# Eight layers in one kernel: the values of differential attention in rounded products with its opening on separate banks, and the experts' first output weights ahead of the weighting

### Which function is being tuned?

```python
# both expert layers, for each expert e (8 golden, 32 top-8); weight(e) comes from a router
h = silu(x @ gate[e]) * (x @ up[e]);  out += (h @ down[e]) * weight(e)

# differential attention: 16 heads, dh = 64
q = (x @ Wq).reshape(b, s, h, 2, dh)
k = (x @ Wk).reshape(b, s, h, 2, dh)
v = (x @ Wv).reshape(b, s, h, 2 * dh)
...
attn1 = jax.nn.softmax(score1, axis=-1)
attn2 = jax.nn.softmax(score2, axis=-1)
lam = jnp.exp(jnp.sum(lambda_q1 * lambda_k1)) - jnp.exp(jnp.sum(lambda_q2 * lambda_k2)) + LAMBDA_INIT
out = jnp.einsum('bhst,bhtd->bhsd', attn1 - lam * attn2, vh)
```

### What does the change do?

Experts: ACT's and POOL's splits of the down weights of chunks 0 and 1 (`down_high`, `down_low`) move ahead; on POOL they stand before all weighting. Top-8 experts: the first two groups of weights are loaded during the closing of the layer before, and DVE's `normalised()` stands ahead of the first chunk. The closing ahead of differential attention writes no `x_feat` (`whole=False`); its memory holds the values, `v_tok`. There, v becomes a job over both heads of a pair and two token tiles, in rounded products; POOL splits the weights (`split_v`); two v jobs stand in the opening and 30 in the turns, 29 of them where the 29 of before stood and one in the last turn. Unit numbering within a pair changes: the head alternates first, then the batch. The opening's k and q of units 0 and 1 go to banks 4 to 7.

```diff
-    SHAPES = {"w_router": ([32, D], F32)}
-    SEMS = ("small_loaded",)
+    EG, F = 4, 96
+    SHAPES = {"w_router": ([32, D], F32), "w_nat": ([P, 2, 2, DC, 4 * 96], F32)}
+    SEMS = ("small_loaded", "w_loaded0", "w_loaded1")
+    def load_group(self, sp, g, slot):
+        for k, n in enumerate(("w1", "v1")):
+            dram = self.env.src[f"L1_ffn_{n}"].rearrange("e (c p) f -> p c e f", p=P)
+            for c in range(DC):
+                sp.dma_start(self.t["w_nat"][:, slot, k, c].rearrange("p (e f) -> p e f", f=self.F),
+                             dram[:, c, bass.ts(g, self.EG), :]).then_inc(self.sem[f"w_loaded{slot}"], 16)
     def load(self, sp):
         sp.dma_start(self.t["w_router"][:], self.env.src["L1_ffn_wg"]).then_inc(self.sem["small_loaded"], 16)
+        for g in range(2):
+            self.load_group(sp, g, g)
...
             if self.started(k, 2):
                 self.hidden_high(act, k - 2, q - 2)
-                self.down_high(act, k - 2, q - 2, down_w)
+                if not (isinstance(k, int) and k < 4):
+                    self.down_high(act, k - 2, q - 2, down_w)
...
-            if self.started(k, 2):
+            if self.started(k, 4):
                 self.down_low(pool, k - 2, q - 2, down_w)
+        for k in range(2):
+            self.down_low(pool, k, k, down_w)
         self.turns(pool, turn)
         for k in (self.chunks - 2, self.chunks - 1):
...
                     act.wait_ge(down_loaded, 16)
+                    for early in range(2):
+                        ge.down_high(act, early, early, down_chunk)
                     act.wait_ge(merged, 6)
...
-                ge.vector_program(dve, between)
+                normalised()
+                ge.vector_program(dve, between, clear=False)
...
-        finish_layer(nc, env, "fin5", HC, hidden, down_t, out=env.out if env.last == 6 else None)
+        finish_layer(nc, env, "fin5", HC, hidden, down_t, out=env.out if env.last == 6 else None, whole=False)
...
+            lam_in = [ctx_tok[:, NT - 1, HEADS - 2 + i // 2, (i % 2) * DH:(i % 2 + 1) * DH] for i in range(4)]
+            lam_prod = ctx_tok[:, NT - 1, HEADS - 3].rearrange("p (i d) -> p i d", d=DH)
...
+            wv_hi, wv_lo = (at.sb(f"wv_{n}", [P, DC, 2 * HD], F32R) for n in ("hi", "lo"))
+            raw_v = lambda c: w[:, :, 2, c, :]
...
-            v_tok = at.sb("v_tok", [P, 2, NT, HD])
+            v_tok = env.x_feat[:].rearrange("p h (t e) -> p h t e", e=HD)
...
+            k_bank = lambda unit: bank[4 + 2 * unit] if isinstance(unit, int) and unit < 2 else bank[7]
+            q_bank = lambda unit: bank[5 + 2 * unit] if isinstance(unit, int) and unit < 2 else bank[7]
+            v_bank = lambda job: bank[4 + job] if isinstance(job, int) and job < 2 else bank[7]
...
-                        sp.wait_ge(proj_made, i * (4 * PROJ) + (slot + 1) * 2 * PROJ)
+                        sp.wait_ge(q_made, i * TURN + (slot + 3))
+                        sp.wait_ge(v_split, i * DC + DC)
                         pre.load_head(sp, i * 2 + (slot + 2), slot)
...
+                def split_v(pair):
+                    both = lambda a, c: a[:, c].rearrange("p (h e) -> p h e", h=2)
+                    for c in range(DC):
+                        nc.gpsimd.tensor_tensor(both(wv_hi, c), raw_v(c), pre.t["zeros"][:].to_broadcast([P, 2, HD]),
+                                                ALU.add).then_inc(v_rounded, 1)
+                    for c in range(DC):
+                        pool.wait_ge(v_rounded, pair * DC + (c + 1))
+                        nc.gpsimd.tensor_tensor(both(wv_lo, c), raw_v(c), both(wv_hi, c).bitcast(F32), ALU.subtract).then_inc(v_split, 1)
+                split_v(0)
                 with pool.Fori(0, PAIRS - 1) as i:
                     for slot in range(2):
-                        pool.wait_ge(proj_made, i * (4 * PROJ) + (slot + 1) * 2 * PROJ)
+                        pool.wait_ge(q_made, i * TURN + (slot + 3))
                         pre.split_head(pool, i * 2 + (slot + 2), slot, i * 48 + 96)
+                    pool.wait_ge(v_made, i * TURN + TURN)
+                    pool.wait_ge(mixed_made, i * TURN + (TURN - 1))
+                    split_v(i + 1)
...
-                    slot, half = (u // 2) % 2, u % 2
-                    cols = slice(half * HALF, (half + 1) * HALF)
-                    if j == 0 and (not isinstance(unit, int) or unit):
+                def project_kq(unit, u, j, out):
+                    slot, b = u % 2, u // 2 % 2
+                    cols = slice(b * HALF, (b + 1) * HALF)
+                    for c in range(DC):
+                        last = product3(nc, out, (w_hi[:, slot, j, c], w_lo[:, slot, j, c]),
+                                        (env.x_hi[:, c, cols], env.x_lo[:, c, cols]), start=c == 0, stop=c == DC - 1)
+                    return last
+                def project_k(unit, u):
+                    if not isinstance(unit, int) or unit > 2:
                         pe.wait_ge(q_low_made, unit)
-                    elif j == 1:
-                        pe.wait_ge(k_low_made, unit + 1)
-                    elif j == 2:
-                        pe.wait_ge(v_read, unit + 1)
-                    if j != 1:
+                    project_kq(unit, u, 0, k_bank(unit)).then_inc(k_made, 1)
+                def project_q(unit, u):
+                    project_kq(unit, u, 1, q_bank(unit)).then_inc(q_made, 1)
+                def project_v(job, m):
+                    for k in range(2):
+                        t = 2 * m + k
                         for c in range(DC):
-                            last = product3(nc, bank[7], (w_hi[:, slot, j // 2, c], w_lo[:, slot, j // 2, c]),
-                                            (env.x_hi[:, c, cols], env.x_lo[:, c, cols]), start=c == 0, stop=c == DC - 1)
-                    else:
-                        for k in range(4):
-                            t = 4 * half + k
-                            for c in range(DC):
-                                last = nc.tensor.matmul(bank[7][:, k * P:(k + 1) * P], x_feat[:, c, t * P:(t + 1) * P],
-                                                        w[:, slot, 2, c, :], start=c == 0, stop=c == DC - 1)
-                    last.then_inc(proj_made, 1)
+                            last = product3(nc, v_bank(job)[:, k * D:(k + 1) * D],
+                                            (env.x_hi[:, c, t * P:(t + 1) * P], env.x_lo[:, c, t * P:(t + 1) * P]),
+                                            (wv_hi[:, c], wv_lo[:, c]), start=c == 0, stop=c == DC - 1)
+                    last.then_inc(v_made, 1)
...
                         if projecting:
-                            if u % 2 == 1:
-                                pe.wait_ge(w_split, i * 2 + ((u + 3) // 2 + 1))
-                            project(unit + 3, u + 3, 0)
+                            if u == 1 or u == 2:
+                                pe.wait_ge(w_split, i * 2 + (u + 2))
+                            project_k(unit + 3, u + 3)
                         context(unit, u, (0, 1))
-                        if projecting:
-                            if u % 2 == 1:
-                                pe.wait_ge(w_loaded[(u + 3) // 2 % 2], i * 48 + 96)
-                            project(unit + 3, u + 3, 1)
+                        if projecting or last and u == 1:
+                            if projecting:
+                                pe.wait_ge(k_low_made, unit + 4)
+                            else:
+                                pe.wait_ge(q_low_made, PAIRS * TURN)
+                            if u == 2:
+                                pe.wait_ge(v_split, i * DC + 2 * DC)
+                            project_v(unit + 2, (u + 2) % TURN)
                         if not (last and u >= 2):
                             score_pair(unit + 2, u % 2, 0)
                             score_pair(unit + 2, u % 2, 1)
                         if projecting:
-                            project(unit + 3, u + 3, 2)
-                pe.wait_ge(w_loaded[0], 48)
+                            pe.wait_ge(v_read, unit + 3)
+                            project_q(unit + 3, u + 3)
                 pe.wait_ge(w_split, 1)
-                for unit in range(2):
-                    for j in range(PROJ):
-                        project(unit, unit, j)
-                for qt in range(QT):
+                project_k(0, 0)
+                project_q(0, 0)
+                pe.wait_ge(w_split, 2)
+                project_k(1, 1)
+                project_q(1, 1)
+                for qt in range(2):
                     score_pair(0, 0, qt)
-                pe.wait_ge(w_split, 2)
-                project(2, 2, 0)
+                pe.wait_ge(v_split, DC)
+                for job in range(2):
+                    project_v(job, job)
+                for qt in range(2, QT):
+                    score_pair(0, 0, qt)
+                pe.wait_ge(q_low_made, 2)
+                project_k(2, 2)
```

(18 more changed lines are left out.)

87 lines of the change are left out of this document (36 added, 51 removed).

### Where does the old version spend its time?

The page is one execution under the profiler, slowest core; times in us unless marked ns, Lnnn a source line. Parts: engine busy times, 40 slices in busy tenths (PEclk is TensorE's granted clock), DMA queues, the critical chain, the costliest instruction groups (busy, mean ns, idle before and its releaser), DMA issues. The chain is left out here.

```text
span 1733.6 us, 28089 instructions
## 1 busy us (share of the span) xinstructions
PE 1569.3 (91%) x9914; PEld 1297.7 (75%) x9914; DVE 1059.9 (61%) x2033; ACT 879.3 (51%) x1964; POOL 467.5 (27%) x527
## 2 busy tenths in 40 slices
PE   7789989999999889998788789789999999997987
PEld 6568868788789778886466467568888888876966
DVE  2664446566575444444577632367878788786965
ACT  3343335565564333333567444256666666665634
POOL 0044534254252055453735041010101001001300
PEclk9799999999999889998899988789999999998999
DMA  4141101000000643310445020100000000001000
GB/s 121 35 130 50 49 24 45 19 0 18 0 1 1 184 118 98 97 49 1 67 56 64 11 75 1 52 19 10 19 9 18 18 9 18 9 1 51 2 1 25
DMA packets 76101, 68.24 MB, mean 39 GB/s; under 512 B 32176, under 2 KB 67208, under 8 KB 76016
## 3 DMA queue, kind: packets, MB, share of 16 engines
q1 hardware_dynamic: 71312, 62.73, 13.6%
q0 software_dynamic: 4704, 4.40, 2.1%
HBM read 56.46 MB, written 1.21 MB: 33 GB/s over the span
## 5 line engine op out<-in xcount | busy, mean ns | idle before, releaser
L2384 ACT ACTIVATE diff_att_probs<-psum,diff_att_neg_max 128x512 f32<-128x512 f32 x256 | 174.7, 696 | 27.5 <-DVE diff_att_neg_max L2446 27.5
L2446 DVE TENSOR_REDUCE diff_att_neg_max<-psum 128x2 f32<-128x1024 f32 x128 | 153.3, 1219 | 24.6 <-PE psum L2284 24.6
L1285 POOL TENSOR_TENSOR gqa_att_probs<-gqa_att_probs,gqa_att_inv_sum 128x128 f32<-128x128 f32 (+3 forms) x128 | 88.3, 721 | 161.6 <-DVE gqa_att_inv_sum L1419 161.6
L2305 PE MATMUL psum<-diff_att_v_tok,diff_att_mixed_t 128*128 128x128 f32 x1024 | 126.4, 277 | 0.8 <-ACT diff_att_mixed_t L2390 0.8
L2305 PEld LDWEIGHTS psum<-diff_att_v_tok,diff_att_mixed_t 128*128 128x128 f32 x1024 | 123.3, 194 | 4.4 <-issue 1.8
L485 POOL TENSOR_TENSOR ahead_w_hi<-ahead_w,ahead_zeros 128x512 fp32r<-128x512 f32 x16 | 16.7, 1041 | 382.1 <-DMA ahead_w<-in_L_attn_Wv 382.1
L905 POOL TENSOR_TENSOR top_scaled<-top_scaled,top_wb 128x512 f32<-128x512 f32 x48 | 65.5, 1369 | 116.9 <-DVE top_scaled L884 87.5
L1380 ACT ACTIVATE gqa_att_probs<-psum,gqa_att_neg_max 128x128 f32<-128x128 f32 (+3 forms) x128 | 66.7, 526 | 55.3 <-DVE gqa_att_neg_max L1413 55.2
L2458 DVE SCALAR_TENSOR_TENSOR diff_att_mixed<-diff_att_probs,diff_att_ratio 128x512 f32<-128x512 f32 x128 | 87.7, 748 | 1.1
L1696 POOL DMA_DIRECT2D mla_att_q_own<-mla_att_parts x144 | 71.3, 504 | 55.7 <-PE psum L1781 51.5
L884 DVE TENSOR_TENSOR top_scaled<-top_gate,psum 128x512 f32<-128x512 f32 x48 | 32.9, 687 | 86.4 <-PE psum L101 64.6
(11 more groups left out here) (496 smaller groups left out, 4862.1 us busy)
## 6 DMA issues: line engine op xcount, KB each, us to landing
top_wb<-top_w_dram SPq DMA_DIRECT2D x16, 384.0 KB, 3.9
golden_wb<-golden_w_dram SPq DMA_DIRECT2D x8, 512.0 KB, 4.9
top_wb<-top_w_dram SPq DMA_DIRECT2D x16, 256.0 KB, 4.2
mla_att_k_feat<-mla_att_parts SPq DMA_DIRECT2D x56, 64.0 KB, 4.6
mla_att_q_own<-mla_att_parts POOLq DMA_DIRECT2D x112, 32.0 KB, 3.9
top_w_nat<-in_L_ffn_w SPq DMA_DIRECT2D x16, 192.0 KB, 3.0
top_w_nat<-in_L_ffn_v SPq DMA_DIRECT2D x16, 192.0 KB, 4.2
top_down_w<-in_L_ffn_w SPq DMA_DIRECT2D x1, 3072.0 KB, 14.6
```

The costliest lines, as they stand in the source:

```text
L1285: last = nc.gpsimd.tensor_tensor(tile, tile, inv_sum[:, s, qt:qt + 1].to_broadcast([P, (qt + 1) * P]), ALU.mult)
L2305: last = nc.tensor.matmul(bank[6][:, qt * P:(qt + 1) * P], mixed_t[:, u % 2, kt, qt * P:(qt + 1) * P], v_tok[:, slot, b * QT + kt, :], sta ...
L2384: last = nc.scalar.activation(probs[:, qt, m, :], bank[2 * (qt % 2) + m], ACT.Exp, bias=neg_max[:, qt, m:m + 1], accum_out=row_sum[:, qt, ...
L2446: nc.vector.tensor_reduce(neg_max[:, qt, :], psum[:, 2 * (qt % 2):2 * (qt % 2) + 2, :], AX.X, ALU.max, negate=True).then_inc(maxed, 1)
```

### How long did it take before?

| | |
|---|---|
| three runs, median | 1726.96 us (1724.66 to 1730.80) |
| profiled execution | 1735.35 us, span 1733.6 us, mean granted clock 0.953 |
| PE | 1569.3 us busy, 91% of the span, 9914 instructions |
| PEld (weight loads) | 1297.7 us, 75% |
| DVE | 1059.9 us, 61% |
| ACT | 879.3 us, 51% |
| POOL | 467.5 us, 27% |

### What happened to the run time?

The edit saved 2.7% of the run time.

The changed kernel takes 1682.30 us (median of four runs, 1681.70 to 1682.54), the kernel before 1728.88 (four runs, 1724.66 to 1733.18): 46.6 us less, a ratio of 0.973 with a 95% interval of 0.9703 to 0.9756. The forecast was 1679.0 and 48.0 us.

A forecast was written before the change was run, and what follows sets the result against it. PE was taken to bound differential attention's loop (397.93 of 398 us busy), with PE standing still in three other stretches. Terms 15.7 + 20.0 + 1.1 + 5.2 + 6.0 = 48.0 us, from the median 1726.96, gave 1679.0; range 1672 to 1695.

The forecast's parts named there:

- The loop: Differential attention's long loop: rounded value jobs take 1.44 us instead of 1.98, 0.54 per unit over 29 units, 15.7 us.
- four passes: Loop's value jobs: a skill page's count for true fp32 products, giving a smaller gain, 0.43 us a unit, 12.4 in all.
- That the loop follows PE: Differential attention's loop: unit shortens with PE to 13.28 us; rival that it doesn't, chance 0.14: 1685, or 1694.7 without gain.
- a sign of being wrong: Loop of differential attention: PE waiting for mix, or value jobs starting late behind v_split or k_lo, would show the forecast wrong.
- The opening: Start of differential attention: k and q of two units in four banks without waits, saving 20.0 us of 43.68.
- My chain: Opening of differential attention: steps from lambda's data, 5.1 us after the first matmul, through copies and scores to unit 0's transposes.
- The closing: Closing before differential attention: without the whole copy, ACT and DVE each drop a copy per half, saving 1.1 us.
- Golden experts: Golden expert layer: with POOL's d_lo ahead of the weightings PE need not stop nor its clock fall, saving 5.2 us.
- Top-8 experts: Top-8 expert layer: with d_lo early, down products start when h_lo ends, saving 6.0 us (5.7 to 7.5 by clock).
- bare weight loads: Slower rival, chance 0.04: in the loop's value jobs, loads of 0.19 us don't lie under matmuls, giving 1745.6 us.
- The splits on POOL: Loop: splits of values' weights, 2.9 to 6.8 us, fit in 9.4 and cost nothing; rival of lateness, chance 0.05, 1686.
- The 30th value job: Unit 29 of the loop: an added value job, covered by a 2.31 us wait for DVE's mix, costs nothing.

The follow-up runs named there:

- the wide fp32 job: Changed kernel with value jobs in four fp32 products of 256 columns on the rounded high parts, in place of 12 rounded ones: 1690.67 us.
- the early d undone: Changed kernel with low and high parts of the down weights of chunks 0 and 1 made behind the weighting again: 1697.11 us, ratio 0.9846.

### Why was the prediction right?

Direction, size and range held: 46.6 us against 48.0. Taken term by term, that is in part luck: two misses of opposite sign, 4.8 us too much in the loop and 3.2 too little in the top-8 layer, nearly cancelled.

*The loop* is the step that was mis-sized: 10.9 us measured for 15.7. I divided the distance between two rows by their count (1.98 us for the old job, 1.44 for the new), but a distance holds the changes of product too. The new job has 0.18 us of them (0.10 at its first step, as much before the scores), and my row for it came from the middle of a long stream of like matmuls, where there are none. Measured: 1.98 to 1.62, and 0.38 us a unit. The Trainium skill ("FP8 and Floating Point Precision", TensorE Precision Notes), whose four passes gave 0.43 a unit and 12.4 us, came nearer than my rows. By the same count the wide fp32 job would be 4 x 4 x 256 / 2.4 GHz = 1.71 us (an estimate by that page of the Trainium skill); it was measured at 1.92, and twelve rounded matmuls, 1.28 by that count, at 1.62. These measurements agree with four passes, with 0.2 to 0.35 us on top in either form; the difference came out near because what the count leaves out is about as much on both sides.

*That the loop follows PE* was right, with less to spare than a glance at the busy shares tells: the chain behind it holds a unit at 13.0 us, and k_lo holds the value job 0.14 us in each unit, which I had named as a sign of being wrong; it did so before the change too.

*The opening*: right in size, 19.5 for 20.0, and the banks were the cause of 12 to 14 of it. My chain began with lambda's arrival, and that was indeed the gate, but it lands between 4.2 and 5.7 us after the first matmul. In the five kernels that leave the opening as changed and where it landed early, the opening is 2.1 to 2.8 us shorter, and in four of them the first unit 1.3 to 1.8 us longer, at half clock.

*The closing*: 1.6 us for 1.1; the same two copies, and PE's clock did not fall in the shorter gap.

*Golden experts*: 5.6 for 5.2, by the steps given. *Top-8 experts*: 9.2 for 6.0. I had kept most of the half clock after the wait. The shorter wait left the clock at full level (1.8 us between the clearing and chunk 4, where I took 0.3), and the wait was 1.28 us in place of 2.7, as the router's rows came back 1.3 us sooner, for which no run shows the cause. In the nine other profiles that leave this layer as changed, the stage saves 7.5 to 9.6 us.

*The rivals*: bare weight loads did not show, steps of 0.12 us stand in the value job with its own loads of 0.19. (The price of that rival holds a slip: 12 x 0.31 less 1.98 is 1.74 and not 1.76 us, which makes 1745.1.) The splits on POOL came in time in every unit. The 30th value job, put at nothing, gains 1.2 us. Which of the other 5.7 us outside the five stages are chance can't be said; without an edit a stage differs by up to 3 us from one profile to the next (from the closing behind the top-8 layer to the one ahead of differential attention it takes 285.1 to 288.3 us in the profiles of this study).

### What carries over to other kernels?

Price a job by what it holds on the engine between its neighbours, not by the pace in the middle of a stream: a change of product cost 0.1 us at each end here, together a third of the forecast gain. Before an engine is relieved in a loop that it binds, run the loop once with less of its work than the change will leave: here 0.96 us less on PE took only 0.40 off the period (13.43 to 13.03), so the next engines stood close behind. And where a low-priority operation stands in an in-order queue ahead of one that the next stage waits for, look at what arrived last by its end time; the row of the wait had named another engine.

### What did the runs show of the hardware?

A wait of PE of 2.4 to 2.8 us ahead of the first scores was followed by half clock in three profiles; one of 1.3 us at the same place, in five profiles, was not. The busy windows of the kernel after, at the long wait and behind it:

```profile
1087.00:1090.00 3.00, 0.36 (x4) 0.11 (x2) 2.45 (x8) 2.15 (x5) 0.00 (x0) 1.00 1.06 357
1090.00:1093.00 3.00, 3.00 (x14) 2.22 (x15) 2.60 (x4) 0.42 (x1) 0.00 (x0) 0.55 0.81 260
```

and of the kernel with the early d undone, at the short one:

```profile
1102.50:1104.00 1.50, 0.18 (x3) 0.17 (x4) 1.50 (x3) 1.28 (x3) 0.00 (x0) 1.00 1.10 377
1104.00:1107.00 3.00, 3.00 (x25) 2.56 (x26) 3.00 (x4) 0.88 (x3) 0.00 (x0) 1.00 1.06 336
```

The clock kept in one place was lost in another: where the scores began early, the clock fell later in most profiles, and the first unit ran at half clock (15.08 to 16.32 us in place of 13.8). Why is open: PE's wait of 1.95 us inside that unit stands in the changed kernel too, where the clock stayed at 1.00 behind it.

Of four small transfers issued in the same way the last landed 4.2 us after the first matmul in eight profiles and at 5.3 to 5.7 in four, and where they are waited for that moved the opening by 2.1 to 2.8 us. The eight are from two chips and three of the four from a third one, so it may go by chip; no run tests that.
